# Gathers of token rows four tiles ahead of the experts' products instead of six

**Profile.** How to read it: one execution, slowest core, us unless ns; L and a number is a source line. 1 busy time by engine, 2 the same in 40 slices (tenths; PEclk the granted TensorE clock), 3 DMA queues, 4 the chain that set the end, 5 groups by cost and what they waited for, 6 DMA issues and landing times.

```text
span 403.6 us, 6628 instructions
## 1 busy us (share of the span) xinstructions
PE 319.8 (79%) x1789; PEld 244.3 (61%) x1789; DVE 227.2 (56%) x814; ACT 174.2 (43%) x433; POOL 247.7 (61%) x253
## 2 busy tenths in 40 slices
PE   0832999999967999987851879999787899999960
PEld 0721678888845766655630566767466587887750
DVE  2793575222373799895595449898846822432213
ACT  1251476555533333333660332333236656555540
POOL 1304677777786787882326477787854277777750
PEclk9999999999988999999995799999998999999995
DMA  7952133111330010000026000000011411622115
GB/s 213 343 113 78 47 99 106 54 54 52 116 83 20 27 26 15 26 15 20 15 87 181 22 13 20 21 20 15 26 34 34 125 46 54 181 81 54 54 40 162
DMA packets 33089, 28.14 MB, mean 70 GB/s; under 512 B 3864, under 2 KB 29984, under 8 KB 33056
## 3 DMA queue, kind: packets, MB, share of 16 engines
q0 software_dynamic: 5888, 12.07, 10.5%
q1 hardware_dynamic: 18848, 11.46, 10.4%
q10 hardware_dynamic: 8320, 4.19, 3.7%
HBM read 16.31 MB, written 11.40 MB: 69 GB/s over the span
## 4 chain that ended last, share of the span: by engine, by line
PE 56%; POOL 15%; DVE 9%; DMA 7%; issue 6%; ACT 5%; SPq 0%; ACTq 0%; POOLq 0%; DVEq 0%
PE bank L563 21%; PE bank L582 14%; POOL kv L451 7%; PE bank L596 6%; PE bank L627 6%; POOL xs L420 4%; POOL y_scr L428 4%; DMA xs<-rows_scr,row_from 3%; PE bank L592 3%; PE bank L512 2%; ACT rows L736 2%; DVE at_lane L970 2%; DMA consts_sb<-consts 1%; PE bank L521 1%; ACT turned L762 1%
## 5 line engine op out<-in xcount | busy, mean ns | idle before, releaser
L563 PE MATMUL bank<-w_sb,turned 128*128 x368 | 132.9, 485 | 6.0 <-ACT silu L749 3.3
L428 POOL DMA_INDIRECT y_scr<-y_sb,row_i x92 | 91.4, 994 | 48.9 <-ACT y_sb L756 32.1
L420 POOL DMA_INDIRECT xs<-rows_scr,row_from x92 | 89.4, 972 | 50.7 <-issue 22.9
L997 DVE TENSOR_TENSOR hid<-silu,bank 128x352 f32<-128x352 f32 x92 | 47.7, 518 | 99.6 <-PE bank L563 96.5
L582 PEld LDWEIGHTS bank<-w_sb,turned 128*128 128x128 f32 x552 | 75.0, 194 | 23.4 <-issue 8.8
L563 PEld LDWEIGHTS bank<-w_sb,turned 128*128 128x128 f32 x368 | 65.9, 198 | 35.5 <-issue 14.5
L582 PE MATMUL bank<-w_sb,turned 128*128 x552 | 79.3, 280 | 6.6 <-ACT turned L762 4.4
L762 ACT ACTIVATE turned<-bank 128x512 f32<-128x512 f32 (+2 forms) x98 | 55.9, 571 | 36.0 <-PE bank L592 19.8
L749 ACT ACTIVATE silu<-bank 128x352 f32<-128x352 f32 x92 | 42.6, 463 | 30.6 <-PE bank L563 26.8
L756 ACT ACTIVATE y_sb<-bank 128x128 f32<-128x128 f32 x92 | 25.4, 276 | 65.9 <-PE bank L582 65.0
L596 PE MATMUL bank<-consts_sb,hid 128*128 128x128 f32 x276 | 46.4, 278 | 0.0
(11 more groups left out here) (102 smaller groups left out, 316.6 us busy)
## 6 DMA issues: line engine op xcount, KB each, us to landing
rows_scr<-rows ACTq DMA_DIRECT2D x8, 512.0 KB, 3.2
back<-y_scr SPq DMA_DIRECT2D x16, 256.0 KB, 3.4
w_sb<-in_L_ffn_w_dram SPq DMA_DIRECT2D x2, 1408.0 KB, 10.6
xs<-rows_scr,row_from POOLq DMA_INDIRECT x92, 2.5
y_scr<-y_sb,row_i POOLq DMA_INDIRECT x92, 2.3
x_sb<-in_L_attn_x_dram SPq DMA_DIRECT2D x4, 256.0 KB, 4.3
w_sb<-in_L_ffn_w_dram SPq DMA_DIRECT2D x2, 512.0 KB, 11.2
out_dram<-x_sb SPq DMA_DIRECT2D x8, 128.0 KB
```

Of the source, the lines that this page charges most:

```text
L420: g.indirect_dma_start(xs[:, n % RING, :], None, rows_scr[b], bass.IndirectOffsetOnAxis(ap=row_from[:, b, j:j + 1], axis=0)).then_inc(xs_i ...
L428: g.indirect_dma_start(y_scr[b], bass.IndirectOffsetOnAxis(ap=row_i[:, b, j:j + 1], axis=0), y_sb[:, b, j, :], None).then_inc(y_out[b], 16)
L563: pe.matmul(up_bank[:, 0:HID], turned[:, i % 2, HC * P:], w[:, bass.ds(expert[i], 1), :], start=True, stop=True).then_inc(S[done], 1)
L997: v.tensor_tensor(hid[:, i % 2, 0:HID], silu[:, i % 2, :], UP3[:, 0:HID], ALU.mult).then_inc(S["hid_ok"], 1)
```

**Timings so far.**

| what | before |
|---|---|
| time, median of 3 runs | 405.83 us (405.42 to 407.03) |
| the profiled execution, its own time | 405.44 us |
| span of that execution | 403.6 us |
| TensorE matmul busy | 319.8 us, 79% |
| GpSimd busy | 247.7 us, 61% |
| VectorE busy | 227.2 us, 56% |
| ScalarE busy | 174.2 us, 43% |
| gathers `xs`, L420 | 92 times, 972 ns each, 89.4 us on GpSimd |
| stores `y_scr`, L428 | 92 times, 994 ns each, 91.4 us on GpSimd |
| gather, from issue to landing | 2.5 us median |
| TensorE idle at L592 until a gather landed | 14.1 us |
| mean granted TensorE clock | 0.956 |

**Reference program.**

```python
x = x + 0.5 * ffn(layernorm(x))       # routed, 8 experts, top 2, hidden 352
x = x + attention(layernorm(x))       # relu(q), relu(k), causal cumulative sums
x = x + 0.5 * ffn(layernorm(x))

# ffn: for each expert e, over the rows routed to it
h = silu(xe @ w1[e]) * (xe @ w3[e])
out = h @ w2[e]                        # added to the token's row
```

**Modification.**

`LEAD` goes from 6 to 4. At turn i, `fetch` now issues the gathers up to tile i+4 instead of tile i+6, and four gathers instead of six are issued ahead of the first turn of each layer. The ring stays at eight buffers.

```diff
--- before.py
+++ after.py
@@ -39,7 +39,7 @@
 VW = HD + 1
 LN_EPS, DEN_EPS, THETA = 1e-5, 1e-6, 10000.0
 RING = 8
-LEAD = 6
+LEAD = 4
 PAIRS = TOPK * TB
 ROWS_ID = PAIRS * P
 PIECES = 4
```

**Outcome.** Change in run time: +1.1%.

| | before | after |
|---|---|---|
| median, all executions | 405.42 us (403.33 to 408.9, 11 runs) | 409.07 us (407.16 to 412.28, 11 runs) |
| ratio to before | | 1.0108, 95% interval 1.0073 to 1.0144 |
| profiled execution, its own time | 405.44 us | 410.97 us |
| span of that execution | 403.6 us | 409.0 us |
| mean granted TensorE clock | 0.956 | 0.954 |

The change costs 1.08%, 4.4 us of 405.42 by the ratio; the medians lie 3.65 us apart. The profiled execution of after lies 1.9 us above its own median, so its trace overstates the loss: 5.4 us of span. GpSimd's busy time hardly moves (247.7 to 248.3 us). TensorE's rises from 319.8 to 322.5 us for the same 1,789 matmuls, and its idle time rises as much; so about half of the longer span is waits that the profile shows as idle, and half is groups of matmuls that take longer.

A forecast was written before the change was run, and what follows sets the result against it. GpSimd's saturated queue of one store and one gather per tile was taken as the bound, with products waiting for gathers at the end. 405.8 + 2.2 (second half) + 0.3 (first half) = 408.3 us, range 406.8 to 410.3.

The forecast's parts named there:

- the loss of 2.5 us: Whole kernel: the predicted slowdown, 2.2 us from the second half plus 0.3 us from the first.
- one term of the sum: First half: 0.3 us put on later combines on VectorE, after TensorE's wait for rstd.
- the base of 405.8 us: Whole kernel: the time before the change, to which the forecast added 2.2 and 0.3 us.
- GpSimd is the slower partner and the lead hides it.: Long stretches of experts' products: gathers 2.56 us per tile, products 2.29 us apart; the lead hides this until used up.
- In the second layer part of the 5.1 us is absorbed, the gather of tile 23 comes 2.2 us later, and all of it reaches the end.: Second half: a 4.41 us wait absorbs part of 2 x 2.56 us; tile 23's gather moves from 322.64 to 324.9 us.
- the prediction's own row: Chain before, at 363.60 us: products wait for a gather, read as the lead being used up.
- In the first layer TensorE falls 3.5 us behind, the wait for rstd (one over the standard deviation, made by GpSimd for the next norm) absorbs it, and 0.3 us remain.: First half: TensorE about 3.5 us behind near 115 us, soon waiting for rstd at 120.36; 0.3 us for later combines.
- The reserve of some 7 us: First half: slack against the 5.1 us later gathers, shrinking by about 0.25 us a tile.
- The attention turns have room for a gather two turns later.: Attention stretches: turns of nearly 7 us have room for the later gather; no cost added.
- The rival, that a wait absorbs nearly all, 406.5 us.: Second half: 4.41 us wait leaves tile 23's gather 0.7 us later, first half loses nothing; within 0.5% had chance 0.38.

**Why the prediction was right or wrong.**

The main cause: GpSimd issues a store and a gather per tile in 2.56 us where the products need 2.3 us, and the lead (how many tiles ahead of the products a gather is issued) is the reserve that hides it. With two turns less of it, products wait for gathers. The change cost 1.08% (4.4 us). With GpSimd's load reduced (every fourth gather left out) and the load of `back` cut to a thirty-second, the lead of 4 cost nothing against a lead of 6: it was 0.76% faster, and the same at like clock (395.9 to 396.3 us at a mean granted clock of 0.955, 395.7 to 397.1 us at 0.96). With the load of `back` alone cut it still cost 0.72%. What the two pairs differ in is GpSimd's work, so most of the cost is put down to its rate; the step between them is 1.5% with an uncertainty of 0.7%, and holds that difference of clock too. The second cause is the load of `back`, the 1 MB of stored y rows that SyncE brings back: beside it a gather took 5.6 us to land instead of 2.5, and with the load cut 2.7 us at most. A lower clock over the whole kernel is no rival: the eleven executions after had 0.953 to 0.958 of full clock in the mean, those of the kernel before that were taken along with the experiments 0.936 to 0.962.

The prediction was 408.3 us, 0.6% above before, range 406.8 to 410.3; measured 409.07 us against 405.42 us. Direction and main cause were right; the loss of 2.5 us was short of the 3.65 us between the medians and the 4.4 us that the ratio gives. That 408.3 us came within 1 us of the measured time is in part luck: one term of the sum was nearly missing, and the base of 405.8 us, a median of three, was 0.4 us too high.

- *GpSimd is the slower partner and the lead hides it.* Right. The shorter lead lost 1.08% as it stood, and lost nothing once GpSimd had a fourth of its gathers less and the load was small.
- *In the second layer part of the 5.1 us is absorbed, the gather of tile 23 comes 2.2 us later, and all of it reaches the end.* Right in kind. With the lead of 4 in the second layer alone the kernel took 406.64 us, +0.37% (0.11 to 0.64%), 1.5 us with 0.4 to 2.6 us possible, so 2.2 us isn't excluded. In the trace after, the gather of tile 23 came 3.3 us later, counted from the layer's first gather (111.4 against 108.2 us), as the stores ahead of it waited 2.0 to 2.3 us for their y. About 1.6 us of that is the clock of that execution: four up products took 2.71 us instead of 1.47 and the down product behind them 1.20 instead of 0.83, so the queue alone makes an estimated 1.7 us. The last gather came 3.4 us later, but the last store only 1.9 us: before, the products didn't hang on the last gathers as tightly as the prediction read from the chain (0.5 us of waits for gathers after 362 us). And that wait, in the prediction's own row, was for a gather that took 4.25 us from issue to landing, not 2.5: a first sign of late landings, read as a sign of the queue only.
- *In the first layer TensorE falls 3.5 us behind, the wait for rstd (one over the standard deviation, made by GpSimd for the next norm) absorbs it, and 0.3 us remain.* This is the step that failed. The reserve of some 7 us that it starts from stands on no row. The rate alone put TensorE 2.55 us behind, and such a lateness is absorbed: with the load of `back` cut to 4 partitions TensorE was 3.0 us behind, and rstd and rope (the attention's first step on GpSimd) still came within 0.01 us of the kernel with the lead of 6. What the prediction left out is that a gather can land late. In the stretch where the reserve is smallest the 1 MB load of `back` runs, and the gather issued at 107.51 us took 5.59 us instead of 2.5. TensorE was then 5.6 us behind, VectorE's combines followed it, rstd waited for them, and rope started 3.6 us later. Before, no product waited for a gather between 45 and 117 us, although the same load ran. With the lead of 4 in the first layer alone the kernel took 407.28 us, +0.37% (-0.06 to 0.80%), and the trace showed the same landing of 5.62 us. The term stood at 0.3 us; that run puts it at 1.5 us, with an interval that reaches from nothing to 3.2 us.
- *The attention turns have room for a gather two turns later.* No product waits for a gather there after either (none from 117 to 213 us). But a gather isn't free in them: with one left out, GpSimd's product of keys and values came 1.0 us sooner behind the store ahead of it.
- *The rival, that a wait absorbs nearly all, 406.5 us.* It fell: the low end of the measured interval is 0.73%, 3.0 us. The stores of tiles 15 and 16 were not ready early, they waited for their y.

What stays open: how the 4.4 us divide between rate and load. Cutting the load moves the cost of the lead from 1.08% to 0.72%, with uncertainties of 0.36% and 0.42%, so the load's share by itself is shown in the traces and not resolved in the times. In the second layer it has one too: beside the same load a gather took 4.42 us, and TensorE waited 1.4 us for it. And single traces can't give each cause its own figure, as executions at one lead put the end of a layer 1 to 3 us apart.

**What to carry to other kernels.**

A prefetch distance is sized against two things: the producer's rate over the whole stretch, since an engine that takes 2.56 us where its consumer takes 2.3 us uses up a turn of lead every nine tiles or so, and the worst landing, which here fell beside a large transfer. Take the worst from the trace of the stretch where the reserve is smallest, not the median. And where an engine issues both the prefetch and the stores, less work on it can be worth more than any distance: leaving out every fourth gather took some 2% off the kernel at either lead, though part of that is work the kernel needs.

**What the runs showed of the hardware.**

A gather of 64 KB took 2.5 us from issue to landing in the median, and 5.59, 5.62 and 5.84 us in three kernels when it was issued beside the 1 MB load of `back`. With that load cut to 4 of 128 partitions and the lead of 4, the gathers issued in the same stretch took 2.7 us at most. The load isn't the only thing that makes a landing late: before, a gather took 4.25 us at 363.60 us, with no such load issued since 345.6 us; what was beside it isn't shown.

Each indirect DMA holds GpSimd for 0.97 to 0.99 us and leaves a gap of 0.30 us, 1.28 us in all, with 64 KB to move. The Trainium skill, page "Perfetto Trace Analysis", section "Summary: the profiler window per engine type", says that the profiler's interval of such a DMA ends when the descriptors are generated, not when the data has moved. The trace agrees: 0.97 us on the engine, 2.5 us to the landing. In the long stretches gathers and stores follow each other every 1.28 us, so the time on the engine and the gap, not the 2.5 us to the landing, set GpSimd's pace.

The lateness may have a good side that I hadn't looked for. Before, TensorE idled 3.21 us ahead of the transposition at 119.23 us, and at 129.92 us a group of four up products took 2.54 us instead of 1.35; the granted clock from 111 to 135 us was 0.86 of full. After, it idled 2.00 us, the group took 1.35 us, and the clock was 0.93. With the load small it was 1.00 at a lead of 4 and 0.93 at 6. The clock has the levels 1.2 and 2.4 GHz, and in the slow group of before it was the lower one (0.50 from 129 to 132 us). Such dips also move: after has one at 191.04 us, where the four products took 2.55 us, and the one at 323.88 us, and before has none at either place. So over the whole kernel the mean clock hardly differs (0.956 before, 0.954 after).
